# A cross-attention and sparse feed-forward kernel: the projections' last product, one group of loads and half of a tile's inner values change their places

## What was changed

- The last unit's product 3 goes from ahead of the first transposes of probabilities to behind the first two slots of attention (step `d` = 0), and VectorE's sum of it goes behind the splits `clo(0, 0)` and `clo(0, 1)`.
- The two buffers of the attention's transposed result change places, and ScalarE waits for that sum at step 1 instead of step 0.
- The keys and queries of group 1 are issued ahead of the first two pieces of Wo.
- The values of group 1 are issued at slot 5 instead of slot 2; those of later groups stay at slot 2.
- In the feed-forward part `hidden(1, 0)` and `hidden(1, 1)` go ahead of the first transposes, `hidden(1, 2)` and `hidden(1, 3)` stand between `low_rank(1)` and the selector products of tile 2, and the four take banks 2, 3, 0, 1 of the plan, where they had banks 0 and 1 in turn.

```diff
--- before.py
+++ after.py
@@ -99,6 +99,7 @@
     out += [two(0, 0, ("h", 0, k)) for k in range(2)]
     out += [(("h", 0, 2), 7), (("h", 0, 3), 6)]
     out += [(("sel", 1, k), 2 + k % 2) for k in range(4)]
+    out += [(("h", 1, k), (2, 3, 0, 1)[k]) for k in range(4)]
     for j in range(PAIRS):
         if j == 0:
             out += [two(4, 1, ("x", 2)), two(4, 1, ("x", 3))]
@@ -111,7 +112,7 @@
         if j % 2 == 0 and j + 3 < PAIRS:
             out.append((("t", j // 2 + 1), 7))
         for k in range(4):
-            if j + 1 < PAIRS:
+            if 0 < j < PAIRS - 1:
                 out.append((("h", j + 1, k), k % 2))
             if j + 2 < PAIRS:
                 out.append((("sel", j + 2, k), 2 + k % 2))
@@ -216,7 +217,7 @@
         sc = [at(f"scores{i}", [P, HG, S], F32, 168 + i) for i in range(2)]
         xres = [at(f"x_tile{i}", [P, D], F32, 172 + 2 * i) for i in range(2)]
         acc = at("attn_sum", [P, PPH, D], F32, 176)
-        cxo = [[at(f"attn_t{i}_{n}", [P, 2, HG, P], F32R, (192, 160)[i] + 4 * k) for k, n in enumerate(("hi", "lo"))]
+        cxo = [[at(f"attn_t{i}_{n}", [P, 2, HG, P], F32R, (160, 192)[i] + 4 * k) for k, n in enumerate(("hi", "lo"))]
                for i in range(2)]
 
         kept = [at(f"w_{n}_to_keep", [P, PIECE], F32R, 136 + 4 * k) for k, n in enumerate(("hi", "lo"))]
@@ -636,6 +637,8 @@
                 store(n, "c21", dve_c21, 1, 0)
             store(NU - 1, "c12", dve_c12, 0, 1)
 
+            load_kt(1)
+            load_qt(1)
             for s in range(SLOTS + 5):
                 it, p = divmod(s, PPH)
                 if 4 <= s:
@@ -646,12 +649,9 @@
                     lead = {"wo": 4, "kept": 3}.get(PIECES[n][0], 1)
                     if n < 2 and s == 0 or n >= 2 and PIECES[n][3] - lead == s:
                         load_piece(n)
-                if s == 0:
-                    load_kt(1)
-                    load_qt(1)
                 if s == 1:
                     load_bias(1)
-                if p == 2 and it + 1 < ITERS:
+                if p == (2 if it else 5) and it + 1 < ITERS:
                     load_v(it + 1)
                 if it + 2 < ITERS:
                     if p == 4:
@@ -876,7 +876,7 @@
 
             def chi(d, h):
                 act.wait_ge(pe_pv, 2 * d + 2)
-                if d == 0:
+                if d == 1:
                     act.wait_ge(dve_c12, NU)
                 elif d >= 2:
                     act.wait_ge(pe_wo, 2 * d - 2)
@@ -1201,8 +1201,6 @@
                     probs(0)
                     probs(1)
                 sum_c21(n)
-            sum_c12(NU - 1)
-
             def split(n):
                 kind, i, cols, _, by_hi, by_lo = PIECES[n]
                 hi, lo = dest(kind, i)
@@ -1346,6 +1344,7 @@
                     clo(d, 0)
                 if d == 0:
                     clo(0, 1)
+                    sum_c12(NU - 1)
                     scores(3)
                     probs(2)
                     probs(3)
@@ -1608,7 +1607,6 @@
                 if n >= NU - 2:
                     scores(n - NU + 2)
                 product(n, 4)
-            product(NU - 1, 3)
             probs_t(0)
             scores(2)
 
@@ -1682,6 +1680,8 @@
                 if d < DUOS:
                     attend(2 * d)
                     attend(2 * d + 1)
+                if d == 0:
+                    product(NU - 1, 3)
                 if d == 1:
                     scores(3)
                 if d and d % 2 == 0 and d + 2 < DUOS:
@@ -1713,6 +1713,8 @@
             f_transpose_x(3)
             hidden(0, 2)
             hidden(0, 3)
+            hidden(1, 0)
+            hidden(1, 1)
             for j in range(PAIRS):
                 prep = j % 2 == 0 and j + 3 < PAIRS
                 for k in range(4):
@@ -1724,8 +1726,11 @@
                         f_transpose_x(j + 3)
                 if prep:
                     low_rank(j // 2 + 1)
+                if j == 0:
+                    hidden(1, 2)
+                    hidden(1, 3)
                 for k in range(4):
-                    if j + 1 < PAIRS:
+                    if 0 < j < PAIRS - 1:
                         hidden(j + 1, k)
                     if j + 2 < PAIRS:
                         selector(j + 2, k)
```

## The computation

```python
# attention, on layernorm(x) and ctx
q = (hidden_q @ Wq).reshape(b, lq, h, dh)
k = (hidden_kv @ Wk).reshape(b, lk, h, dh)
v = (hidden_kv @ Wv).reshape(b, lk, h, dh)
score = jnp.einsum('bqhd,bkhd->bhqk', q, k) * scale + position_bias
probs = jax.nn.softmax(jnp.where(mask, score, -inf), axis=-1)
ctx = jnp.einsum('bhqk,bkhd->bqhd', probs, v).reshape(b, lq, h * dh)
attn = ctx @ Wo
# feed-forward: in each block of 32 only the inner value with the largest low-rank estimate counts
inter = xf @ c1_w.T @ c2_w.T
idx = argmax(inter in blocks of 32)
h = relu(einsum(w1[idx], xf))
ffn = einsum(h, w2t[idx])
# the whole
x = x + tanh(g_xattn) * attn(layernorm(x), ctx)
x = x + tanh(g_ffn) * ffn(layernorm(x))
```

## Where the time went without the edit

| | |
|---|---|
| time, median of 3 runs (lowest to highest) | 1872.03 us (1870.86 to 1874.09) |
| the profiled execution's own time | 1874.85 us |
| its span in the profile | 1873.0 us |
| TensorE matmul busy | 1846.8 us (99%) |
| VectorE busy | 1070.9 us (57%) |
| GpSimd busy | 966.2 us (52%) |
| ScalarE busy | 695.5 us (37%) |
| moved by DMA | 359.51 MB, mean 192 GB/s |

### Profiler output for the unedited kernel

The page is one execution under the profiler, slowest core; times in us unless marked ns, Lnnn a source line. Parts: engine busy times, 40 slices in busy tenths (PEclk is TensorE's granted clock), DMA queues, the critical chain, the costliest instruction groups (busy, mean ns, idle before and its releaser), DMA issues.

```text
span 1873.0 us, 37912 instructions
## 1 busy us (share of the span) xinstructions
PE 1846.8 (99%) x15304; PEld 1591.1 (85%) x15304; DVE 1070.9 (57%) x1746; ACT 695.5 (37%) x1773; POOL 966.2 (52%) x766
## 2 busy tenths in 40 slices
PE   8999999999999999999989999999999989999999
PEld 7899988899998888888878888888888778888887
DVE  5333457333345455334356667787667787776763
ACT  4332233322333333333345556555555422222221
POOL 5867688866668888778724334343433121111110
PEclk9999999999999999999999999999999999999999
DMA  5555566644455554467658878798886640000000
GB/s 168 198 176 169 177 200 212 204 158 147 152 181 185 191 186 167 165 223 250 215 225 322 334 281 319 291 387 321 315 321 256 245 181 23 23 28 25 27 12 17
DMA packets 129693, 359.51 MB, mean 192 GB/s; under 512 B 12016, under 2 KB 53360, under 8 KB 118512
## 3 DMA queue, kind: packets, MB, share of 16 engines
q1 hardware_dynamic: 129520, 357.09, 53.2%
HBM read 229.11 MB, written 127.93 MB: 191 GB/s over the span
## 4 chain that ended last, share of the span: by engine, by line
PE 75%; DVE 3%; DMA 1%; issue 1%; ACT 1%; SPq 0%; DVEq 0%
PE bank L1439 21%; PE bank L1441 21%; PE bank L1440 21%; PE bank L1542 3%; PE bank L1506 3%; PE bank L1522 2%; PE bank L1663 1%; PE bank L1640 1%; DVE attn_sum L1248 0%; DMA x_tile<-in_x 0%; DMA x_tile<-x 0%; ACT scores L863 0%; DVE attn_sum L1244 0%; PE bank L1619 0%; DVE attn_t_lo L1227 0%
## 5 line engine op out<-in xcount | busy, mean ns | idle before, releaser
L1439 PE MATMUL bank<-tokens_hi,wkq_hi 128*128 128x512 f32 x888 | 347.6, 391 | 4.8 <-DVE tokens_lo L1043 2.3
L725 POOL TENSOR_TENSOR wkq_lo<-raw_wkq,wkq_hi 128x768 fp32r<-128x768 f32 x126 | 284.1, 2274 | 126.1 <-ACT wkq_hi L827 125.8
L1440 PE MATMUL bank<-tokens_lo,wkq_hi 128*128 128x512 f32 x888 | 346.4, 390 | 0.0
L1441 PE MATMUL bank<-tokens_hi,wkq_lo 128*128 128x512 f32 x888 | 346.2, 390 | 0.0
L1439 PE MATMUL bank<-wv_s_hi,tokens_hi 128*128 128x256 f32 x896 | 254.2, 284 | 0.0
L1441 PE MATMUL bank<-wv_s_hi,tokens_lo 128*128 128x256 f32 x896 | 253.5, 283 | 0.0
L1440 PE MATMUL bank<-wv_s_lo,tokens_hi 128*128 128x256 f32 x896 | 253.5, 283 | 0.0
L1439 PE MATMUL bank<-wo_hi,attn_t_hi 128*128 128x512 f32 x512 | 206.0, 402 | 2.3 <-DVE attn_t_lo L1227 2.3
L1439 PEld LDWEIGHTS bank<-tokens_hi,wkq_hi 128*128 128x128 f32 x888 | 167.2, 188 | 41.1 <-issue 3.8
L1441 PE MATMUL bank<-wo_hi,attn_t_lo 128*128 128x512 f32 x512 | 199.9, 390 | 0.0
L1440 PE MATMUL bank<-wo_lo,attn_t_hi 128*128 128x512 f32 x512 | 199.5, 390 | 0.0
(11 more groups left out here) (146 smaller groups left out, 3706.7 us busy)
## 6 DMA issues: line engine op xcount, KB each, us to landing
k_t<-c SPq DMA_DIRECT2D x128, 256.0 KB, 2.4
v_by_token<-c SPq DMA_DIRECT2D x128, 256.0 KB, 2.3
q_t<-c SPq DMA_DIRECT2D x128, 256.0 KB, 2.3
kt<-k_t SPq DMA_DIRECT2D x16, 2048.0 KB, 9.4
qt<-q_t SPq DMA_DIRECT2D x16, 2048.0 KB, 13.9
v<-v_by_token SPq DMA_DIRECT2D x16, 2048.0 KB, 12.3
raw_wkq<-in_wk SPq DMA_DIRECT2D x32, 512.0 KB, 4.0
raw_wv<-in_wv SPq DMA_DIRECT2D x16, 1024.0 KB, 5.5
```

Of the source, the lines that this page charges most:

```text
L725: pool.tensor_tensor(lo, job_raw(r)[:, a:b, :], hi.bitcast(F32), ALU.subtract)\
L1439: pe.matmul(o, a[0], b[0], start=first_mm, stop=False, skip_group_check=not grouped)
L1440: pe.matmul(o, a[0], b[1], start=False, stop=False, skip_group_check=not grouped)
L1441: return pe.matmul(o, a[1], b[0], start=False, stop=last_mm, skip_group_check=not grouped)
```

## Forecast, written ahead of the run

TensorE was taken to bound the kernel, busy 1846.8 of 1873.0 us. The terms -2 + 4 + 2.5 gave +4.5 us, rounded up to +5 for the query load sharing the queue: 1877.0 us, range 1872.0 to 1881.0.

## Measured

Change in run time: +0.76%.

The changed kernel takes 1887.1 us (median of 6 runs, 1885.37 to 1887.55), against 1872.4 us for the kernel before measured beside it (6 runs, 1870.86 to 1874.23): ratio 1.0076, 95% interval 1.0063 to 1.0088. It is 14.7 us slower, outside the forecast range. The profiled execution took 1887.51 us, its span is 1885.7 us. The spans of the two profiles differ by 12.7 us, 2 us less than the medians do, since the profiled execution of the kernel before (1874.85 us) was 2.4 us over its median and that of the changed kernel 0.4 us.

The account below looks back on a forecast made before the run.

Parts of the forecast that it names:

- gain at the first seam: First seam: the moved product fills idle time and keys and queries leave earlier; 2 us won in all.
- the wait for the values, against before: First seam, attention of slot 8: values of group 1 land at 1003 us, 4 us of waiting against before.
- slow clock behind it: First seam: about 2.5 us more if the clock falls again, as behind the 2.62 us wait.
- second seam: Feed-forward part: inner products partly fill old waits, new waits arise; net gain 0 to 1 us, taken as 0.
- the 6 us wait: First seam: TensorE comes for the values about 2 us sooner, so it waits some 6 us for them.
- When the values land: First seam: issued at about 989.3 us behind piece 2 and group 2's keys, landing 13.9 us later, until 1003 us.
- When TensorE wants the values: First seam: the attention reading them began at 998.98 us; TensorE would come there about 2 us sooner.
- The gain at the first wait: First seam, 2.32 us wait for the first attention split: moved product fills about 1.2 us, part of 2 us won.
- about 4 us of new waits: Second seam: selector products of tile 2 wait for the banks that tile 1's picks free; about 4 us.
- 4 to 5 us of old ones: Second seam: 4.4 us waiting on the split of picked values, 1.4 us beside it, partly filled by 5.5 us of inner products.

Follow-up runs that it names:

- a third trace: Inner values of tile 1 ahead of the transposes, in banks 2, 3, 0, 1, and nothing else changed against the kernel before; 1875.56 us, 1.0011.

## Afterwards

### Why the prediction was wrong

The direction was right and the size was not: +5 us was forecast, +14.7 measured.

**The main cause.** Issuing the values of group 1 at slot 5 instead of slot 2 makes TensorE wait 7.27 us for them ahead of slot 8's attention and run at half clock behind that wait (2.2 us). Put back at slot 2 in the changed kernel, they took its ratio to the kernel before from 1.0076 to 1.0026 (1.0017 to 1.0036), which is 9.4 us, or 7.9 us by the medians. Made late in the kernel before, and nothing else, they cost as much: 1.0050 (1.0037 to 1.0064), 9.4 us, or 8.7 us by the medians. The forecast named this mechanism: the queue stands at the third piece of weights (piece 2), and the values leave behind it and behind 2 MB of keys. Of these two the keys weigh more in the wait: with the values issued one place earlier, ahead of the keys, they landed 9.5 us after their issue instead of 14.2, the wait was 0.48 us in the execution that was traced, and the ratio was 1.0043 (1.0028 to 1.0059). The Trainium skill, "DMA: Bandwidth & Descriptors", section "Queues, rings and completion order", says that on each DMA engine the descriptors of one issuing engine are consumed in ring order. These landings agree with that rule: 0.47 us behind 2 MB of keys the values landed 4.7 us later than without the keys ahead of them.

**What failed in the sum.** The forecast was -2 us (gain at the first seam) + 4 us (the wait for the values, against before) + 2.5 us (slow clock behind it) + 0 (second seam) = 4.5 us. One entry is counted twice and four terms are off:

- *The 2 us gain stands in the sum twice.* The forecast had the attention of slot 8 start when the values land, at 1003 us, against 998.98 before. That is 4 us later whatever TensorE gains ahead of it, and the sooner arrival was already set against the 6 us wait. Taking off 2 us once more gave 4.5 us; its own terms make 6.5 us.
- *When the values land (forecast 1003 us, 4 us after they were wanted before).* Slot 8's attention started 7.1 us later than before (1006.00 against 998.91 us). The values left at 991.69 us, not at the 989.3 forecast. The forecast held piece 2 fixed at 988.5 us, but that time hangs on a chain that the change also moves: the last product comes 3.1 us later and its store 3.6 us, so the loads behind the store are later too, the bias lands at 985.9 instead of 983.6 us, and GpSimd, which adds the mask to the bias first, splits the weights 2.4 us later.
- *When TensorE wants the values (forecast: 2 us sooner than 998.98).* In the changed kernel it came at 998.73 us, hardly sooner. And the 998.98 of that one trace was late itself: it has 3.68 us for 64 score products behind the query wait, against 2.02 us at full clock. With the late values alone the same products took 2.09 us, TensorE came at 996.0 us and waited 7.00 us. This slow stretch comes and goes between executions: in a third trace with the same code there the products took 3.28 us. The profiled execution of the kernel before took 1874.85 us, its median was 1872.4, so a difference worked out from that profile comes out too small.
- *The gain at the first wait (forecast 2 us).* This step failed outright. The moved product did fill the first wait (2.3 us before, 0.7 after), and TensorE began the next transposes 0.43 us sooner. But the store behind it stands ahead of all loads of group 1, and alone the moved product made the kernel 6.1 us slower (1.0033, 1.0021 to 1.0044), with a 6.77 us wait for the queries. Having the keys and queries first hides most of that: they skip 1 MB of other loads, though they are issued at 966.7 us instead of 964.1. What is left are the unchanged wait for the queries (2.87 us) and a wait for scores that need the late bias: 1.20 us in the changed kernel, 2.41 us with the values back at slot 2. The two parts together, which no run has by themselves, cost about 0.15% (1.0026 less the 0.0011 of the second seam), 2.8 us with a wide interval, where 2 us of gain were forecast.
- *The second seam (forecast 0).* It costs 2.1 us alone (1.0011, 1.0003 to 1.0020) and 2.7 us between the traces of before and after. The forecast set about 4 us of new waits against 4 to 5 us of old ones that inner products would fill. Of 5.8 us of old waits only 2.9 us went, and 3.8 us of new ones came (2.4 us with this part alone). In banks 2 and 3 the inner products stand where the selector products of tile 2 go next, and these now wait for VectorE's picks. Worse, the picks and the selector products take turns: VectorE's second pick comes behind the block maximum of the first selector product, which it gets only once TensorE's wait for the first pick is over. That ring gives a wait of 2.07 us (2.06 with this part alone) between two selector products, where before there was none. By the granted clock TensorE also ran at half clock for about 10 us in this seam instead of 7.

The term for the clock behind the wait came out near its size: 2.5 us forecast, 2.2 measured, by the time from slot 8's attention to slot 10's (11.4 against 9.2 us), with a granted clock of 0.59. The Trainium skill, "TensorE: Matmul & The Clock Gate", section "Part 1: The HAM clock gate", has the gate at half rate by default and activity releasing it. This trace agrees in direction: the granted clock was 0.56 in the last 6 us of the 7.27 us wait and 0.59 in the 6 us of work behind it.

From 4.5 us to 14.7 us it is then 2 us for the gain counted twice, 3.1 for the later landing, 2.7 for the second seam and 0.7 elsewhere, 0.3 less for the clock, and 2 us by which the medians differ more than the two profiles.

The parts do not add up to the whole: late values, moved product, keys and queries first, and the inner values, each alone in the kernel before, cost 0.50, 0.33, -0.04 and 0.11%, in all 0.90%, and the change cost 0.76%. The load order hides part of what the product delays (a query wait of 2.87 us instead of 6.77).

What stays open is why the keys and queries first, which took the 2.6 us wait away in the one trace of that kernel, moved the median by only 1.3 us (0.9996, 0.9987 to 1.0004). Of the 2 us by which the medians of before and after differ more than the two profiles, the slow stretch in the profile of before gives the direction; the size is not shown.

### What to carry to other kernels

Before a load is moved back in an in-order queue, find the blocking wait that it moves behind, and the loads that it moves behind: here three slots in the program were 22 us on the queue (969.52 us with the values at slot 2, 991.69 at slot 5), since the queue stood at a piece whose buffer another engine frees. Work moved to fill an idle gap is to be followed to its store and to the loads that share its queue or reuse its buffers: filling 1.6 us of idle time delayed four loads by more than it gained. And a single trace's time of need can hold a slow-clock stretch that other executions lack; compare the same instructions elsewhere in the trace before a wait is subtracted from it. Where a landing sets the time, what an engine gains ahead of it is not to be taken off again.

### What the runs showed of the hardware

- The landing of a 2 MB load depends on what was issued ahead of it: 9.5 us with 0.5 MB directly ahead, 14.0 and 14.2 us with 2.5 MB ahead, while some 400 GB/s were moved (400 and 407 in the two).
- Half clock followed some waits of 2 to 3 us and not others. Behind the wait for the queries the 64 score products took 3.68 us (wait 2.62), 3.30 us (2.87) and 3.28 us (2.23), but 2.08 us (2.85) and 2.09 us (2.24). Behind each of the three waits of about 7 us (6.77, 7.00, 7.27) they ran slow (3.68, 2.94, 3.46 us). A wait's length alone does not tell its whole price: two executions with the same code at the first seam took 50.2 and 48.4 us there, and only 0.4 us of the 1.8 between them is the wait itself.
